# A state-space mixer: the kernel of the next piece in parts, and the projection behind the scores

## The chip, the cores and the metric

The kernel is one program on one core of a Trainium2 chip. The metric is the device time of one execution in microseconds. It is written with explicit queues: each engine (PE is TensorE, DVE VectorE, ACT ScalarE, POOL GpSimd, SP SyncE) gets its own list of instructions and waits on semaphores, so the order on an engine is the order in which the code emits it. PEld is the load of weights on TensorE, which may overlap a product.

## The reference

It builds tokens from 16 images (27 x 27 patches, one class token, 77 text tokens, 192 wide, 807 rows per image), and then adds three parts. The one that matters here is the mixer in the middle:

```python
proj = x @ w_in
gate, vraw, params = jnp.split(proj, [D_INNER, 2 * D_INNER], axis=-1)
v = silu(causal depthwise convolution of vraw, 4 taps)
bc = (v @ w_bc).reshape(Bsz, T, N_HEADS, 2, D_STATE)
Bm = _l2norm(bc[..., 0, :]); Cm = _l2norm(bc[..., 1, :])
def step(carry, inp):
    z, xs = carry
    bu = Bt[..., :, None] * ut[..., None, :]
    z = s * (z - d * a * xs + d * bu)
    xs = xs + d * z
    y = jnp.einsum('bhn,bhnp->bhp', Ct, xs)
    return ((z, xs), y)
gated = (y + D_skip * u) * silu(gate)
return gated @ w_out
```

There are 6 heads of 64 channels and 8 states. Before the mixer stands a normalisation, behind it a feed-forward layer, and at last eight experts of which each token takes two.

## The kernel before, in words

The stages follow one another with a barrier between them: tokenizer, normalise, `step_kernels`, `mixer`, feed-forward, experts, combine.

The scan is not done step by step. Time is cut into 7 pieces of 120 steps. `step_kernels` works out, for all pieces, images and heads at once, how a value put in at step s shows at step t inside the piece. In 120 steps VectorE makes a row (ring), TensorE transposes it (L586), ScalarE copies it into `stage` (L516), and SP stores it to memory in 15 groups of 8 steps (L484) as `kern_rows`, with `stage` in two halves. One piece of it is 120 x 120 x 96 values, 5,400 KB.

`mixer` works on 112 tiles, a tile being one piece of one image: the 16 images of piece 0, then those of piece 1, and so on. It is a software pipeline. A slot of it handles one tile in each of its functions, with a lag: `(3, scores)` means that the function scores works on the tile that entered three slots ago. `in_order` emits the functions of a slot in the order of its list. For TensorE the list is project (4), states_in (2), scores (3), values (0), scan (3), turned (2), gates (0), gated (3). VectorE's slot is written out in `slot` (L989): conv taps 0 and 1 (tile lag 1), output (4), sums (2), kernel_by (3), conv tap 2, unit (2), conv tap 3, skipped_in, gating and new_state (3). `mixer_turns` makes the loops: per piece four slots in a row, then a call of `boundary` (SP alone does something there), then a loop of 6 x 2 slots.

The lines that the text speaks of:
- SP: L745 loads x_t for values and gates, two slots ahead; L750 loads x; L753 loads a piece of `kern_rows` into one of the two halves of `kern`. Two pieces are loaded at the start, and the others in `boundary`, each when the half is free.
- TensorE: L1044 projection (waits for gyt), L1063 the products for B and C (waits for crt of the tile before), L1067 transposes of v, L1052 scores, L1028 values, L1076 to L1087 the scan (L1080 needs m), L1019 and L1020 transposes of B and C (need bcn and cr), L1036 gates, L1095 transposes of the gated result.
- VectorE: L987 output (needs L1044), L939 sums (needs L881), L957 m, scores times kernel (needs L1052), L946 bcn (needs the norm of GpSimd, L806 and L809), L910 scales the weights once.
- ScalarE: L848, L850 copies of B and C (bt, cm), L856 crt, L863 values, L894 gyt. GpSimd: L822 cr and br.

The scores' operands bt and cm have 48 rows (6 heads x 8 states).

Of the kernel before, what the change touches and what calls it, by code (L numbers as in the profile page):

```python
# [12 lines left out]
F32 = mybir.dt.float32  # L13
# [14 lines left out]
L = 120  # L28
CH = 7
# [12 lines left out]
CB = CH * B  # L42
ROWS = 4
KW = L + 2
FF = 768
NE = 8
HID = 512
# [375 lines left out]
class Steps:  # L423

    def __init__(self, sp, ctx):
# [3 lines left out]

        self.phi = sp.sb(ctx, "st_phi", [EP, 2, CB])

def step_kernels(nc, sp, c, params, kern_rows, steps):

# [4 lines left out]
    with sp.phase() as ctx:  # L440
# [20 lines left out]
        units = sb("units", [CB, 2, H, L])  # L461
        z_end = sb("z_end", [CB, H, KW])
        ends = sb("ends", [CB, 2, EP])
        stage = sb("stage", [L, 2, CH, TG, SEQ])
        acc = [sp.ps(ctx, f"kn_acc{i}", [128, 1024]) for i in range(2)]
        s_const, s_par, s_mem = sem("const"), sem("par"), sem("mem")
        s_prep, s_alink = sem("prep"), sem("prep_act")
# [6 lines left out]
        with nc.Block() as block:  # L474
            @block.sync
            def _(eng):
                pv = params.rearrange("(q h) (b c t) -> q c b h t", q=2, b=B, c=CH)
                for q, dst in ((0, a_raw), (1, d)):
                    for ci in range(CH):
                        eng.dma_start(dst[B * ci:B * ci + B, :, :], pv[q, ci]).then_inc(s_par, 16)  # L480
                eng.dma_start(ident[:, :], c["ident"]).then_inc(s_const, 16)
                for g in range(NGRP):
                    eng.wait_ge(s_kept, TG * g + TG)
                    eng.dma_start(kern_rows.rearrange("c s t e -> s c (t e)")[:, :, TG * SEQ * g:TG * SEQ * (g + 1)],  # L484
                                  stage[:, g % 2, :, :, :].rearrange("s c t e -> s c (t e)")).then_inc(s_store[g % 2], 16)
                for p in range(2):
                    eng.wait_ge(s_store[p], 16 * ((NGRP + 1 - p) // 2))

            @block.gpsimd
            def _(eng):  # L490
# [9 lines left out]
            @block.scalar  # L500
            def _(eng):
                eng.wait_ge(s_prep, 1)
                eng.activation(lg[:, :, :].rearrange(flat), lg[:, :, :].rearrange(flat), ACT.Exp, scale=-1.0).then_inc(s_alink, 1)
                eng.activation(d[:, :, :].rearrange(flat), d[:, :, :].rearrange(flat), ACT.Exp, scale=-1.0).then_inc(s_alink, 1)
                eng.wait_ge(s_alink, 2)
                eng.activation(lg[:, :, :].rearrange(flat), lg[:, :, :].rearrange(flat), ACT.Ln, bias=1.0).then_inc(s_alink, 1)

                def heads(n):
                    return acc[n % 2][0:L, 0:128 * H].rearrange("t (h e) -> t h e", h=H)[:, :, 0:CB]

                for t in range(L):
                    g = t // TG
                    eng.wait_ge(s_turned, t + 1)
                    if t % TG == 0 and g >= 2:
                        eng.wait_ge(s_store[g % 2], 16 * (g // 2))
# [85 lines left out]
                ins.then_inc(s_turned, 1)  # L601

def mixer_turns(eng, slot, boundary):

    half = B // 2

    def emit(c, j, q, first):  # L610
        inside = not isinstance(j, int)

        def tile(lag):
            b = 2 * j + (q - lag)
            if inside or b >= 0:
                return (c, b, (q - lag) % 2, c * half + j + (q - lag) // 2) if inside or b < B else None
            return None if first else (c - 1, B + b, (q - lag) % 2, c * half + j + (q - lag) // 2)

        slot(tile)

    def chunk(c, first=False, last=False):
        for n in range(4):
            emit(c, n // 2, n % 2, first)
        if not first and not last:
            boundary(c)
        with eng.Fori(2, half) as j:
            for q in range(2):
                emit(c, j, q, first)

    chunk(0, first=True)  # L630
# [19 lines left out]
def mixer(nc, sp, c, x_rows, xt, kern_rows, steps, x2_rows):  # L650
# [8 lines left out]
    with sp.phase() as ctx:  # L659
# [15 lines left out]
        head_col = sb("head_col", [H * NS, H])  # L675
        half = sb("half", [L, 2 * H])

        kern = sb("kern", [L, 2, L, SEQ])
        halo = sb("halo", [128, B, 3, 3])
        state = sb("state", [EP, B, DI])  # L680

# [12 lines left out]
        br = sb("br", [L, 2, EP])  # L694
        cr = sb("cr", [L, 2, EP])
        tb = sb("tb", [EP, 2, EP])
        bt = sb("bt", [H * NS, 2, L])
        cm = sb("cm", [H * NS, 2, H, L])
        crt = sb("crt", [EP, 2, L])
        m = sb("m", [L, 2, H, L])  # L700
        gy = sb("gy", [L, 2, DI])
# [25 lines left out]
        with nc.Block() as block:  # L727
            @block.sync
            def _(eng):
# [22 lines left out]
                def load_kernel(ci):  # L752
                    eng.dma_start(kern[:, bass.ds(ci % 2, 1), :, :].rearrange("s q t e -> s (q t e)"),  # L753
                                  kern_rows[bass.ds(ci, 1)].rearrange("o s t e -> s (o t e)")).then_inc(s_kern, 16)

                load_kernel(0)
                eng.wait_ge(s_kern, AHEAD + 16)
                load_kernel(1)

                def boundary(ci):  # L760
                    eng.wait_ge(e["m"], done(ci * B - 1))
                    settle(eng, sp.settled)
                    eng.wait_ge(s_kern, AHEAD + 16 * ci + 16)
                    settle(eng, sp.settled)
                    load_kernel(ci + 1)

                mixer_turns(eng, in_order((0, load_xt), (3, load_x)), boundary)

            @block.gpsimd
            def _(eng):  # L770
                eng.memset(half[:, :], -0.5).then_inc(s_mem, 1)
                eng.memset(halo[:, :, :, :], 0.0).then_inc(s_mem, 1)
                eng.memset(state[:, :, :], 0.0).then_inc(s_mem, 1)
                eng.wait_ge(s_mem, 3)
                eng.wait_ge(s_const, 16 * 10)

                def halos(ci, b, p, i):
# [58 lines left out]
                mixer_turns(eng, in_order((2, step), (2, norms), (2, weighted), (2, skipped), (0, halos)), lambda ci: None)  # L836

            @block.scalar
            def _(eng):

                eng.wait_ge(s_const, 16 * 10)

                def masked(ci, b, p, i):
# [4 lines left out]
                    eng.activation(bt[:, p, :], b_bc[0:H * NS, 128:128 + L], ACT.Copy)  # L848
                    for h in range(H):
                        ins = eng.activation(cm[:, p, h, :], b_bc[0:H * NS, 128 + L:128 + 2 * L], ACT.Copy, scale=head_col[:, h:h + 1])  # L850
                    ins.then_inc(e["cm"], 1)

                def unit_c(ci, b, p, i):
# [42 lines left out]
                def store(ci, b, p, i):  # L896
# [2 lines left out]
                    eng.dma_start(tile(x2_rows, ci, b), x2[:, p, :]).then_inc(s_store[p], 16)  # L899

                mixer_turns(eng, in_order((2, squares), (2, inputs), (1, silu), (2, masked), (2, unit_c), (0, values),
                                          (3, gated), (0, gates), (4, store)), lambda ci: None)
                for p in range(2):
                    eng.wait_ge(s_store[p], AHEAD + 16 * (NT // 2))

# [1 line left out]
            def _(eng):  # L907
# [42 lines left out]
                def kernel_by(ci, b, p, i):  # L950
                    k = ci * B + b
                    eng.wait_ge(e["smm"], done(k))
                    eng.wait_ge(e["ymm"], done(k - 2))
                    eng.wait_ge(s_kern, AHEAD + 16 * ci + 16)
# [47 lines left out]
                    other(3, gating)  # L1002
                    other(3, new_state)

                mixer_turns(eng, slot, lambda ci: None)

            @block.tensor
            def _(eng):
                eng.wait_ge(s_const, 16 * 10)
                eng.wait_ge(s_w, 2)  # L1010
                eng.wait_ge(s_mem, 3)

                def turned(ci, b, p, i):
                    k = ci * B + b
# [74 lines left out]
                def gated(ci, b, p, i):  # L1089
# [694 lines left out]
def program(nc, a, out, upto=9, keep="Internal"):  # L1784
    with ExitStack() as outer:
# [16 lines left out]
        kern_rows = nc.dram_tensor("kern_rows", (CH, L, L, SEQ), F32, kind=keep).ap()  # L1802
# [81 lines left out]
```

## Time and profile before

| what | value |
|---|---|
| three runs | 4245.76, 4245.73, 4242.68 us, median 4245.73 |
| profiled execution | 4238.62 us, span 4236.9 us |
| PE, PEld, DVE, ACT, POOL busy | 3257.4, 2660.3, 2051.2, 1140.0, 1663.9 us |
| kernel-building, 509 to 783 | DVE busy 244.43 us, PE 147.26, granted clock 0.55 |
| mixer, 797 to 2250 | PE busy 1187.05 us, DVE 805.27, granted clock 0.92 |
| of it 797 to 868 | PE 0.00 us, DMA share 0.84 |
| of it 891 to 1060 | PE 152.59 us, granted clock 1.00, DMA share 0.09 |
| of it 1060 to 1101 | PE 26.89 us, granted clock 0.83, DMA share 0.69 |

### The profile page before, as it was taken

The numbers are of one execution on the slowest core, as the hardware profiler recorded it, in microseconds if no ns is written. First come the engines' busy times: TensorE is split into PE (matmuls) and PEld (weight loads), VectorE is DVE, ScalarE is ACT, GpSimd is POOL, SyncE is SP. The second block draws the span as 40 slices with busy tenths as digits, with TensorE's granted clock in tenths as the row PEclk, the third lists the DMA queues.
The fourth block names the chain that finished last, engine by engine and source line by source line (L and its number), as shares of the span: only waits on it lengthen the run. The fifth ranks groups of instructions, "written<-read, shape, count | busy, mean of one in ns | idle before, by whom it ended". The sixth has DMA issues, their size and how long they took to land. (4 is left out here: it accounts for less than half of the span.)

```text
span 4236.9 us, 64072 instructions
## 1 busy us (share of the span) xinstructions
PE 3257.4 (77%) x17514; PEld 2660.3 (63%) x17514; DVE 2051.2 (48%) x5597; ACT 1140.0 (27%) x2983; POOL 1663.9 (39%) x2268
## 2 busy tenths in 40 slices
PE   8966464178898888889987999993999999999000
PEld 8942253156565665656665888882888888888000
DVE  1134589346565555656652666663333333333333
ACT  0023232123333333333332444441222222222000
POOL 0023244235454444445542677776011111000677
PEclk9965655589999999999997999995999999999555
DMA  6645375620312303030002333323222222221444
GB/s 199 216 142 150 91 177 117 133 51 26 74 45 52 71 25 73 25 73 24 24 22 65 81 84 85 77 72 82 78 65 83 64 84 63 63 60 53 127 136 132
DMA packets 298967, 356.59 MB, mean 84 GB/s; under 512 B 81324, under 2 KB 262317, under 8 KB 296997
## 3 DMA queue, kind: packets, MB, share of 16 engines
q1 hardware_dynamic: 223868, 235.85, 22.3%
q10 hardware_dynamic: 49937, 67.80, 4.6%
q0 software_dynamic: 25088, 52.07, 4.5%
q8 instruction: 33, 0.54, 0.1%
q14 instruction: 41, 0.34, 0.0%
HBM read 185.10 MB, written 172.26 MB: 84 GB/s over the span
## 5 line engine op out<-in xcount | busy, mean ns | idle before, releaser
L1736 POOL DMA_INDIRECT cb_f<-answers,cb_idx x224 | 226.0, 1009 | 302.3 <-DVE cb_idx L1749 233.0
L1677 PE MATMUL ex_bank<-ex_w,ex_ht 128*128 128x192 f32 x2048 | 342.9, 326 | 0.0
L1677 PEld LDWEIGHTS ex_bank<-ex_w,ex_ht 128*128 128x128 f32 x2048 | 336.0, 190 | 4.9
L1639 DVE TENSOR_TENSOR ex_ht<-ex_sil,ex_bank 128x512 f32<-128x512 f32 x256 | 176.0, 688 | 331.4 <-ACT ex_sil L1612 331.3
L1028 PE MATMUL mx_bank<-mx_xts,mx_wg 96*128 96x120 f32 x1344 | 188.5, 293 | 138.6 <-DMA mx_xts<-x_t 138.6
L928 DVE SCALAR_TENSOR_TENSOR mx_cv<-mx_vb,mx_cw,mx_cv 128x120 f32<-128x120 f32 x1008 | 293.4, 344 | 0.0
L1612 ACT ACTIVATE ex_sil<-ex_bank 128x512 f32<-128x512 f32 x256 | 153.3, 599 | 516.2 <-PE ex_bank L1666 516.2
L1028 PEld LDWEIGHTS mx_bank<-mx_xts,mx_wg 96*128 96x128 f32 x1344 | 167.8, 201 | 195.5 <-issue 195.5
L586 PE MATMUL kn_acc<-kn_ident,kn_ring 112*120 112x112 f32 x726 | 148.6, 376 | 168.0 <-DVE kn_ring L568 151.5
L809 POOL TENSOR_TENSOR mx_rn<-mx_rs,mx_half 120x12 f32<-120x12 f32 x112 | 257.4, 2298 | 21.0 <-POOL mx_rs L806 21.0
L1247 POOL DMA_INDIRECT slots<-ff_z,ff_sidx x224 | 227.8, 1017 | 96.1 <-issue 81.8
L1588 POOL DMA_DIRECT2D ex_w<-in_w x8 | 6.5, 815 | 628.9 <-PE ex_bank L1677 627.6
L1629 DVE CAST ex_zt_head<-ex_bank 128x512 fp32r<-128x512 f32 x128 | 82.4, 686 | 339.1 <-PE ex_bank L1650 339.1
L586 PEld LDWEIGHTS kn_acc<-kn_ident,kn_ring 112*120 112x120 f32 x726 | 115.0, 202 | 201.9 <-DVE kn_ring L568 143.2
L1448 PE MATMUL ff_bank<-ff_w,ff_gt 128*120 128x192 f32 x1344 | 237.0, 339 | 0.0
L1044 PE MATMUL mx_bank<-mx_wout,mx_gyt 128*120 128x192 f32 x672 | 140.9, 347 | 122.2 <-ACT mx_gyt L894 122.2
L957 DVE TENSOR_TENSOR mx_m<-mx_bank,mx_kern 120x360 f32<-120x360 f32 x224 | 163.8, 771 | 143.4 <-PE mx_bank L1052 142.3
L1448 PEld LDWEIGHTS ff_bank<-ff_w,ff_gt 128*120 128x120 f32 x1344 | 231.9, 193 | 0.0
L1661 PE MATMUL ex_bank<-ex_zt_rest,ex_w_low_head 128*128 128x512 f32 x512 | 205.5, 401 | 5.4 <-issue 5.4
L925 DVE TENSOR_SCALAR mx_cv<-mx_vb,mx_cw 128x120 f32<-128x120 f32 x336 | 76.5, 283 | 269.9 <-ACT mx_vb L863 269.9
L875 ACT ACTIVATE mx_vt<-mx_cv 128x360 f32<-128x360 f32 x112 | 56.4, 503 | 537.6 <-DVE mx_cv L928 537.6
L1665 PE MATMUL ex_bank<-ex_zt_rest,ex_w_high 128*128 128x512 f32 x512 | 200.3, 391 | 0.0
(228 smaller groups left out, 7872.4 us busy)
## 6 DMA issues: line engine op xcount, KB each, us to landing
kern_rows<-kn_stage SPq DMA_DIRECT2D x15, 2520.0 KB, 14.4
mx_kern<-kern_rows SPq DMA_DIRECT2D x7, 5400.0 KB, 30.8
slots<-tk_zeros ACTq DMA_DIRECT2D x8, 3072.0 KB, 11.3
ex_z<-slots SPq DMA_DIRECT2D x64, 384.0 KB, 3.8
answers<-ex_ans SPq DMA_DIRECT2D x64, 384.0 KB, 2.4
nm_h<-h_rows SPq DMA_DIRECT2D x28, 360.0 KB, 4.2
x_rows<-nm_x ACTq DMA_DIRECT2D x28, 360.0 KB, 4.7
x_t<-nm_xts ACTq DMA_DIRECT2D x28, 360.0 KB, 5.1
```

Of the source, the lines that this page charges most:

```text
L586: ins = eng.transpose(acc[n % 2][0:L, 128 * h:128 * h + CB], src(h), ident[0:CB, 0:CB])
L809: eng.tensor_tensor(rn[:, p, :], rs[:, p, :], half[:, :], ALU.pow).then_inc(e["rn"], 1)
L928: ins = eng.scalar_tensor_tensor(cv[:, p, f, :], vb[:, p, f, tap:tap + L], cw[:, f, tap:tap + 1], cv[:, p, f, :], ALU.mult, ALU.add)
L957: ins = eng.tensor_tensor(m[:, p, 3 * part:3 * part + 3, :], b_s[part][0:L, 0:3 * L].rearrange("q (h t) -> q h t", h=3), kv.rearrange("q h ...
L1028: mm = eng.matmul(b_v[:, L * f:L * f + L], wg[:, kk, DI + 128 * f:DI + 128 * f + 128], xts[:, p, kk, :], start=(kk == 0), stop=(kk == 1))
L1247: eng.indirect_dma_start(out=slots[:, :], out_offset=IndirectOffsetOnAxis(ap=sidx[:, p, k, j:j + 1], axis=0), in_=z[:, p, j, :], in_offset ...
L1448: ins = eng.matmul(o, gt[:, p, f, L * j:L * j + L], w2[:, f, :], start=(f == 0), stop=(f == NF - 1))
L1639: eng.tensor_tensor(ht[:, p, f, :], sil[:, f % 2, :], bank[3 + 2 * (f % 2)][:, :], ALU.mult).then_inc(e["h"], 1)
L1661: eng.matmul(o, w_low[0][:, px, cols], zts[1][:, p, 0, :], start=True, stop=False)
L1665: eng.matmul(o, w_high[:, px, cols], zts[1][:, p, 1, :], start=False, stop=False)
L1677: ins = eng.matmul(o, ht[:, p, f, 128 * j:128 * j + 128], w2[:, px, f, :], start=(f == 0), stop=(f == NH - 1))
L1736: eng.indirect_dma_start(out=f[:, p, k, j, :], out_offset=None, in_=answers[:, :], in_offset=IndirectOffsetOnAxis(ap=idx[:, p, k, j:j + 1] ...
```

## The change

- `kern` is made in `Steps`, so that it lives through both stages. `step_kernels` puts its `stage` into the second half of it, stores piece 0 of each group straight into the first half (L489 of the changed kernel), and pieces 1 to 6 to memory.
- The mixer loads no kernel at its start. In the twelve looped slots of each piece SP loads a twelfth (10 of the 120 t) of the next piece's kernel, behind its two other loads. `boundary` is gone.
- bt and cm get 96 rows, of which rows 48 to 95 are zeroed once by GpSimd, so the scores multiply 96 rows instead of 48.
- TensorE's list begins with states_in and scores, and project follows.

```diff
-        stage = sb("stage", [L, 2, CH, TG, SEQ])
+        stage = steps.kern[:, 1, :, :].rearrange("s t e -> s (t e)")[:, 0:2 * CH * TG * SEQ].rearrange(
+            "s (p c t e) -> s p c t e", p=2, c=CH, t=TG)
...
                     eng.wait_ge(s_kept, TG * g + TG)
+                    eng.dma_start(steps.kern[:, 0, TG * g:TG * (g + 1), :].rearrange("s t e -> s (t e)"),
+                                  stage[:, g % 2, 0, :, :].rearrange("s t e -> s (t e)")).then_inc(s_store[g % 2], 16)
                     eng.dma_start(kern_rows.rearrange("c s t e -> s c (t e)")[:, :, TG * SEQ * g:TG * SEQ * (g + 1)],
-                                  stage[:, g % 2, :, :, :].rearrange("s c t e -> s c (t e)")).then_inc(s_store[g % 2], 16)
+                                  stage[:, g % 2, 1:CH, :, :].rearrange("s c t e -> s c (t e)")).then_inc(s_store[g % 2], 16)
...
     def chunk(c, first=False, last=False):
         for n in range(4):
             emit(c, n // 2, n % 2, first)
-        if not first and not last:
-            boundary(c)
         with eng.Fori(2, half) as j:
             for q in range(2):
                 emit(c, j, q, first)
+                if ahead is not None and not last:
+                    ahead(c, 2 * j + (q - 4))
...
-        bt = sb("bt", [H * NS, 2, L])
-        cm = sb("cm", [H * NS, 2, H, L])
+        bt = sb("bt", [EP, 2, L])
+        cm = sb("cm", [EP, 2, H, L])
...
-                load_kernel(0)
-                eng.wait_ge(s_kern, AHEAD + 16)
-                load_kernel(1)
-
-                def boundary(ci):
+                def load_kernel(ci, n):
                     eng.wait_ge(e["m"], done(ci * B - 1))
                     settle(eng, sp.settled)
-                    eng.wait_ge(s_kern, AHEAD + 16 * ci + 16)
+                    eng.wait_ge(s_kern, AHEAD + 16 * (L // PT) * ci)
                     settle(eng, sp.settled)
-                    load_kernel(ci + 1)
+                    eng.dma_start(kern[:, bass.ds((ci + 1) % 2, 1), bass.ds(n * PT, PT), :].rearrange("s q t e -> s (q t e)"),
+                                  kern_rows[bass.ds(ci, 1), :, bass.ds(n * PT, PT), :].rearrange("o s t e -> s (o t e)")).then_inc(s_kern, 16)
...
+                eng.memset(bt[:, :, :], 0.0).then_inc(s_mem, 1)
+                eng.memset(cm[:, :, :, :], 0.0).then_inc(s_mem, 1)
...
-                mixer_turns(eng, in_order((4, project), (2, states_in), (3, scores), (0, values), (3, scan), (2, turned), (0, gates),
-                                          (3, gated)), lambda ci: None)
+                mixer_turns(eng, in_order((2, states_in), (3, scores), (4, project), (0, values), (3, scan), (2, turned), (0, gates),
+                                          (3, gated)))
```

TensorE's order in a looped slot of the mixer before; wout and gyt are the projection's operands, wbc and vt those of states_in, cm and bt those of the scores:

```order
L1044 MATMUL mx_bank<-mx_wout,mx_gyt 120x192 x3
L1059 REGISTER_ALU
L1063 MATMUL mx_bank<-mx_wbc,mx_vt 120x96 x3
L1067 MATMUL mx_bank<-mx_ident,mx_vt 120x128 x3
L1052 MATMUL mx_bank<-mx_cm,mx_bt 120x360 x2
L1025 REGISTER_ALU
L1028 MATMUL mx_bank<-mx_xts,mx_wg 128x120 x6
```

And the same slot in the changed kernel, whose lines stand five further down:

```order
L1064 REGISTER_ALU
L1068 MATMUL mx_bank<-mx_wbc,mx_vt 120x96 x3
L1072 MATMUL mx_bank<-mx_ident,mx_vt 120x128 x3
L1057 MATMUL mx_bank<-mx_cm,mx_bt 120x360 x2
L1049 MATMUL mx_bank<-mx_wout,mx_gyt 120x192 x3
L1030 REGISTER_ALU
L1033 MATMUL mx_bank<-mx_xts,mx_wg 128x120 x6
```

The projection has moved from the head of the slot to behind the scores; the rest of the slot, and VectorE's slot, are as they were.

SP's order before, in a middle piece: the end of its four first slots, the load of the kernel, and the start of the loop.

```order
L745 DMA mx_xts<-x_t 96x2x120
L750 ISA
L750 DMA mx_xin<-x_rows 120x192
L763 REGISTER_ALU
L753 ISA
L753 REGISTER_ALU
L753 DMA mx_kern<-kern_rows 120x11520
L626 UNCONDITIONAL_BRANCH
```

SP's order in the changed kernel, one slot of the loop in a middle piece (st_kern is the same tile as mx_kern):

```order
L753 DMA mx_xts<-x_t 96x2x120
L757 ISA
L758 ISA
L758 DMA mx_xin<-x_rows 120x192
L764 ISA
L766 ISA x2
L766 DMA st_kern<-kern_rows 120x960
```

The one load of 11,520 values per row between two slots has become a load of 960 values per row in each looped slot, behind the load of x.

## Rows read from the trace of the kernel before

**Rows 1.** Waits of PE in the mixer: us in total, times, longest.

```profile
PE mx_bank L1028 <- DMA mx_xts<-x_t: 138.6, 6, 81.9
PE mx_bank L1044 <- ACT mx_gyt L894: 122.2, 112, 2.0
```

**Rows 2.** Timeline of the mixer's start: start us, us, engine, line, idle before.

```profile
804.55 33.30 SPq L753 DMA_DIRECT2D mx_kern<-kern_rows  x2
...
809.92 1.14 DVE L910 TENSOR_SCALAR mx_wg<-mx_wg,mx_n 96x768 f32<-96x768 f32 x2 [28.06 <-DMA mx_dskip<-in_d_skip]
...
868.50 2.89 PE L1028 MATMUL mx_bank<-mx_xts,mx_wg 96*128 96x120 f32 x12 [81.85 <-DMA mx_xts<-x_t]
```

**Rows 3.** Transfers by line: count, KB each, median us to landing.

```profile
kern_rows<-kn_stage SPq DMA_DIRECT2D x15, 2520.0 KB, 14.4
mx_kern<-kern_rows SPq DMA_DIRECT2D x7, 5400.0 KB, 30.8
...
mx_xts<-x_t SPq DMA_DIRECT2D x112, 90.0 KB, 2.4
```

**Rows 4.** Waits of the kernel-building stage, 500 to 790.

```profile
ACT kn_stage L516 <- DMA kern_rows<-kn_stage: 18.6, 4, 7.8
```

**Rows 5.** Timeline of SP at the second piece's fourth slot.

```profile
1062.39 0.36 SPq L753 DMA_DIRECT2D mx_kern<-kern_rows  x1
1066.74 0.61 SPq L745 DMA_DIRECT2D mx_xts<-x_t  x1
```

**Rows 6.** Timeline of DVE, its bcn in the 2nd, 17th and 110th tile.

```profile
893.16 0.24 DVE L946 TENSOR_TENSOR mx_bcn<-mx_bank,mx_rn 120x96 f32<-120x96 f32 x1
...
1062.51 0.24 DVE L946 TENSOR_TENSOR mx_bcn<-mx_bank,mx_rn 120x96 f32<-120x96 f32 x1
...
2193.03 0.24 DVE L946 TENSOR_TENSOR mx_bcn<-mx_bank,mx_rn 120x96 f32<-120x96 f32 x1
```

**Rows 7.** Timeline of one ordinary slot's head.

```profile
1055.62 0.27 ACT L856 ACTIVATE mx_crt<-mx_bank 96x120 f32<-96x120 f32 x1
...
1056.12 0.48 ACT L894 ACTIVATE mx_gyt<-mx_bank 128x360 f32<-128x360 f32 x1
...
1056.65 0.93 PEld L1044 LDWEIGHTS mx_bank<-mx_wout,mx_gyt 128*120 128x120 f32 x6 [1.32 <-ACT mx_gyt L894]
...
1057.56 0.77 PEld L1063 LDWEIGHTS mx_bank<-mx_wbc,mx_vt 128*120 128x120 f32 x6
...
1058.12 0.36 DVE L987 TENSOR_TENSOR mx_x<-mx_bank,mx_xin 120x192 f32<-120x192 f32 x1 [0.21 <-PE mx_bank L1044]
...
1058.75 0.89 PEld L1052 LDWEIGHTS mx_bank<-mx_cm,mx_bt 48*120 48x120 f32 x4 [0.17 <-issue]
...
1060.15 1.42 PEld L1028 LDWEIGHTS mx_bank<-mx_xts,mx_wg 96*128 96x128 f32 x12 [0.51 <-issue]
```

**Rows 8.** Timeline behind a late sum, where the norm's chain runs alone.

```profile
1094.13 0.36 DVE L987 TENSOR_TENSOR mx_x<-mx_bank,mx_xin 120x192 f32<-120x192 f32 x1 [13.65 <-DMA x_rows<-mx_x]
...
1094.86 1.44 DVE L957 TENSOR_TENSOR mx_m<-mx_bank,mx_kern 120x360 f32<-120x360 f32 x2 [0.21 <-issue]
...
1097.64 0.26 DVE L946 TENSOR_TENSOR mx_bcn<-mx_bank,mx_rn 120x96 f32<-120x96 f32 x1 [0.58 <-POOL mx_rn L809]
...
1098.17 0.64 POOL L822 TENSOR_TENSOR mx_cr<-mx_bcn,st_coef 120x48 f32<-120x48 f32 x2 [0.56 <-DVE mx_bcn L946]
```

**Rows 9.** Timeline of two ordinary slots: cr, the products with m, and turned.

```profile
1063.02 0.86 POOL L822 TENSOR_TENSOR mx_cr<-mx_bcn,st_coef 120x48 f32<-120x48 f32 x2 [1.00 <-DVE mx_bcn L946]
...
1073.31 1.44 PEld L1080 LDWEIGHTS mx_bank<-mx_u,mx_m 120*120 120x120 f32 x12 [0.26 <-DVE mx_m L957]
...
1075.73 0.10 PEld L1019 LDWEIGHTS mx_bank<-mx_ident,mx_bcn 120*48 120x48 f32 x1 [0.16 <-issue]
```

**Rows 10.** Timeline of PE's loads in the fourth slot, which has no projection.

```profile
885.17 0.14 PEld L1019 LDWEIGHTS mx_bank<-mx_ident,mx_bcn 120*48 120x48 f32 x2 [2.62 <-issue]
...
887.90 1.18 PEld L1063 LDWEIGHTS mx_bank<-mx_wbc,mx_vt 128*120 128x120 f32 x6 [0.61 <-issue]
```

More of the change, by code:

```diff
@@ L44 @@
 KW = L + 2
+PT = 10
 FF = 768
@@ L431, in __init__ @@
         self.phi = sp.sb(ctx, "st_phi", [EP, 2, CB])
+        self.kern = sp.sb(ctx, "st_kern", [L, 2, L, SEQ])
 def step_kernels(nc, sp, c, params, kern_rows, steps):
@@ L483, in _ @@
                     eng.wait_ge(s_kept, TG * g + TG)
+                    eng.dma_start(steps.kern[:, 0, TG * g:TG * (g + 1), :].rearrange("s t e -> s (t e)"),
+                                  stage[:, g % 2, 0, :, :].rearrange("s t e -> s (t e)")).then_inc(s_store[g % 2], 16)
                     eng.dma_start(kern_rows.rearrange("c s t e -> s c (t e)")[:, :, TG * SEQ * g:TG * SEQ * (g + 1)],
-                                  stage[:, g % 2, :, :, :].rearrange("s c t e -> s c (t e)")).then_inc(s_store[g % 2], 16)
+                                  stage[:, g % 2, 1:CH, :, :].rearrange("s c t e -> s c (t e)")).then_inc(s_store[g % 2], 16)
                 for p in range(2):
-                    eng.wait_ge(s_store[p], 16 * ((NGRP + 1 - p) // 2))
+                    eng.wait_ge(s_store[p], 32 * ((NGRP + 1 - p) // 2))
             @block.gpsimd
@@ L514, in _ @@
                     if t % TG == 0 and g >= 2:
-                        eng.wait_ge(s_store[g % 2], 16 * (g // 2))
+                        eng.wait_ge(s_store[g % 2], 32 * (g // 2))
                     eng.activation(stage[:, g % 2, :, t % TG, :].rearrange("s c (h b) -> s h c b", h=H),
@@ L601, in _, with mixer_turns @@
                 ins.then_inc(s_turned, 1)
-def mixer_turns(eng, slot, boundary):
+def mixer_turns(eng, slot, ahead=None):
     half = B // 2
@@ L676, in mixer @@
         half = sb("half", [L, 2 * H])
-        kern = sb("kern", [L, 2, L, SEQ])
+        kern = steps.kern
         halo = sb("halo", [128, B, 3, 3])
@@ L750, in load_x @@
                     eng.dma_start(xin[:, p, :], tile(x_rows, ci, b)).then_inc(s_xin[p], 16)
-                def load_kernel(ci):
-                    eng.dma_start(kern[:, bass.ds(ci % 2, 1), :, :].rearrange("s q t e -> s (q t e)"),
-                                  kern_rows[bass.ds(ci, 1)].rearrange("o s t e -> s (o t e)")).then_inc(s_kern, 16)
-                load_kernel(0)
-                eng.wait_ge(s_kern, AHEAD + 16)
-                load_kernel(1)
-                def boundary(ci):
+                def load_kernel(ci, n):
                     eng.wait_ge(e["m"], done(ci * B - 1))
                     settle(eng, sp.settled)
-                    eng.wait_ge(s_kern, AHEAD + 16 * ci + 16)
+                    eng.wait_ge(s_kern, AHEAD + 16 * (L // PT) * ci)
                     settle(eng, sp.settled)
-                    load_kernel(ci + 1)
-                mixer_turns(eng, in_order((0, load_xt), (3, load_x)), boundary)
+                    eng.dma_start(kern[:, bass.ds((ci + 1) % 2, 1), bass.ds(n * PT, PT), :].rearrange("s q t e -> s (q t e)"),
+                                  kern_rows[bass.ds(ci, 1), :, bass.ds(n * PT, PT), :].rearrange("o s t e -> s (o t e)")).then_inc(s_kern, 16)
+                mixer_turns(eng, in_order((0, load_xt), (3, load_x)), load_kernel)
             @block.gpsimd
@@ L773, in _ @@
                 eng.memset(state[:, :, :], 0.0).then_inc(s_mem, 1)
-                eng.wait_ge(s_mem, 3)
+                eng.memset(bt[:, :, :], 0.0).then_inc(s_mem, 1)
+                eng.memset(cm[:, :, :, :], 0.0).then_inc(s_mem, 1)
+                eng.wait_ge(s_mem, 5)
                 eng.wait_ge(s_const, 16 * 10)
@@ L834, in skipped @@
                                       dskip[:, :].unsqueeze(2).to_broadcast([L, H, P]), ALU.mult).then_inc(e["ud"], 1)
-                mixer_turns(eng, in_order((2, step), (2, norms), (2, weighted), (2, skipped), (0, halos)), lambda ci: None)
+                mixer_turns(eng, in_order((2, step), (2, norms), (2, weighted), (2, skipped), (0, halos)))
             @block.scalar
@@ L841, in _ @@
                 eng.wait_ge(s_const, 16 * 10)
+                eng.wait_ge(s_mem, 5)
                 def masked(ci, b, p, i):
@@ L847, in masked @@
                     eng.wait_ge(e["smm"], done(k - 2))
-                    eng.activation(bt[:, p, :], b_bc[0:H * NS, 128:128 + L], ACT.Copy)
+                    eng.activation(bt[0:H * NS, p, :], b_bc[0:H * NS, 128:128 + L], ACT.Copy)
                     for h in range(H):
-                        ins = eng.activation(cm[:, p, h, :], b_bc[0:H * NS, 128 + L:128 + 2 * L], ACT.Copy, scale=head_col[:, h:h + 1])
+                        ins = eng.activation(cm[0:H * NS, p, h, :], b_bc[0:H * NS, 128 + L:128 + 2 * L], ACT.Copy, scale=head_col[:, h:h + 1])
                     ins.then_inc(e["cm"], 1)
@@ L901, in _ @@
                 mixer_turns(eng, in_order((2, squares), (2, inputs), (1, silu), (2, masked), (2, unit_c), (0, values),
-                                          (3, gated), (0, gates), (4, store)), lambda ci: None)
+                                          (3, gated), (0, gates), (4, store)))
                 for p in range(2):
@@ L953, in kernel_by @@
                     eng.wait_ge(e["ymm"], done(k - 2))
-                    eng.wait_ge(s_kern, AHEAD + 16 * ci + 16)
+                    eng.wait_ge(s_kern, AHEAD + 16 * (L // PT) * ci)
                     for part in range(2):
@@ L1003, in slot @@
                     other(3, new_state)
-                mixer_turns(eng, slot, lambda ci: None)
+                mixer_turns(eng, slot)
             @block.tensor
@@ L1010, in _ @@
                 eng.wait_ge(s_w, 2)
-                eng.wait_ge(s_mem, 3)
+                eng.wait_ge(s_mem, 5)
                 def turned(ci, b, p, i):
@@ L1801, in program @@
             return
-        kern_rows = nc.dram_tensor("kern_rows", (CH, L, L, SEQ), F32, kind=keep).ap()
+        kern_rows = nc.dram_tensor("kern_rows", (CH - 1, L, L, SEQ), F32, kind=keep).ap()
         with ExitStack() as ctx:
```

## The prediction

> **What bounds the kernel now.** I read the waits by engine first, then the timeline at the three places that they point to (the mixer's start, the step from one piece to the next, one ordinary slot), and the list of transfers for their sizes. The change touches only the kernel-building stage and the mixer, so the other stages stand as they are.
>
> The waits of TensorE in the mixer have two large entries [rows 1]. The first is 138.6 us in six waits, one of 81.9 us, of the value projection L1028 for the transfer of x_t. The other is 122.2 us in 112 waits, one per slot, of the output projection L1044 for ScalarE's copy L894.
>
> The first entry is not about x_t itself: that transfer is 90 KB and lands in 2.4 us by the median [rows 3]. It stands behind a kernel load of 5,400 KB that takes 30.8 us [rows 3]. At the start SP issues kernel loads one after the other from 804.55, and the first product starts at 868.50, though the scaled weights are ready when VectorE has finished L910 at 809.92 + 1.14 = 811.06 [rows 2]. At a piece's fourth slot the load of the next piece goes out at 1062.39 and x_t at 1066.74, behind it [rows 5]; VectorE's sum then waits 13.65 us for a transfer too [rows 8].
>
> What a step between pieces costs is read from VectorE's L946, which runs once per slot: 893.16 to 1062.51 are 15 slots without a load, 11.29 us each. From 893.16 to 2193.03 there are 108 slots in 1299.87 us; 108 x 11.29 = 1219.3 [rows 6]. So the five steps cost 80.6 us together, 16.1 each, with the slow clock after each gap in it.
>
> Inside a slot the chain is this [rows 7]: ScalarE copies crt at 1055.62 (0.27 us) and gyt at 1056.12 (0.48), and TensorE, which needs gyt for its first product in the slot, has been without a weight load for 1.32 us when it starts at 1056.65.
>
> **Part 1, the first piece on chip and no load ahead of x_t: -57.4 us.** After the change nothing stands on SP between the constants and the first x_t. That is issued where the first kernel load was, at 804.55, and lands 2.4 us later [rows 2, 3], before the weights are ready at 811.06. First product then instead of 868.50: 57.4 us. The two added memsets on GpSimd run beside the constants' transfers, which VectorE waited 28.06 us for [rows 2]; without that cover they would add their own length, of which these rows say nothing; up to 811.06 it is hidden. The pipeline's filling is the same as before.
>
> **Part 2, the next piece in twelve parts: -80.6 us.** A part is 450 KB, a twelfth of 30.8 us or 2.6 us of the queue's time; with a small transfer's 2.4 us as its latency about 5 us [rows 3]. SP issues it behind the load of x, two slots ahead of use, when L987 is done, and the next x_t goes out 5 to 8 us after that (L987 at 1058.12 and x_t at 1066.74 now [rows 5, 7], L987 later by two or three then), so it finds the queue nearly or wholly empty. The part's first wait (m of the last tile of the piece before) is over by then: m runs in the third slot and the first part goes out while TensorE is in that slot or the next. Its second wait is for parts that were issued four slots earlier. Both are free, and what is behind them on SP (x_t) has more than a slot of room. I cost this at the whole 80.6 us as gain, with 70 as its lower end if the parts graze x_t or x.
>
> **Part 3, the kernel-building stage: +2 us.** The same 2,520 KB per group now go as 360 KB on chip and 2,160 KB to memory, with one more issue. The stage is bound by VectorE but for the first groups, where ScalarE waits 18.6 us in four waits for the buffer [rows 4]. An issue costs about 0.4 us (rows of SP: 0.36, [rows 5]); four groups and the tail give 2. Bounds: -3 if writes that stay on chip are quicker, +8 if each of the waits lengthens by a seventh of 14.4 us [rows 3, 4].
>
> **Part 4, the slot's new order: about 0.** This is the part on which I had to choose. TensorE's slot now begins with L1063, which needs crt, not gyt. It may start 0.7 us earlier (crt ends at 1055.89, gyt at 1056.60 [rows 7]). But the projection L1044 now ends later in the slot, and VectorE's queue is in order: `output` (L987, needs L1044) stands ahead of `sums` (L939), and on sums hangs GpSimd's norm, then L946, L822, and TensorE's L1019. So I walk that loop, from the slot's start S:
> - S to L1052: 1.19 (1057.56 to 1058.75); L1052 to what follows it: 1.40 (1058.75 to 1060.15); L1044 to L987: 1.47 (1056.65 to 1058.12) [rows 7]. Sum 4.06.
> - L987 to L946 with nothing else in the way: 3.51 (1094.13 to 1097.64); to L822: 0.53 (1098.17) [rows 8]; L822: 0.64 [rows 8] to 0.86 [rows 9]; semaphore 0.05 (gyt's end 1056.60 to L1044 at 1056.65 [rows 7]).
> - L1019 to the next slot's L1063, where no projection stood between: 2.73 (885.17 to 887.90) [rows 10].
>
> That is 11.52 to 11.74 with today's scores. The scores at full height take something off. Around L1052 (48 rows) TensorE's weight loads idle 0.17 us before and 0.51 behind [rows 7]. I take 0.36 of the 0.68 off as what another product of this width would not show, and get 11.16 to 11.38, against 11.29 now. I use 11.30, so +1 us over 108 slots. The bounds are 10.84 (all 0.68 off, the short L822) and 11.74 (nothing off, the long one). The second chain, through m, is shorter: L987 to L957 0.73, its 1.44, 0.05, L1080 to L1019 2.42 [rows 8, 9], in all 3.70 + 4.64 + 2.73 = 11.07. The projection's waits of 1.09 us that go are thus given back: TensorE will wait for m at L1080 and for cr at L1019 instead.
>
> **Sum.** The profiled execution took 4238.6 us (span 4236.9 and 1.7 around it). 4238.6 - 57.4 - 80.6 + 2 + 1 = 4103.6. The median of the runs, 4245.7, is 7.1 above the profiled one; carried over: 4111.
>
> **The rivals.**
> - A, the forecast (73%): slot 11.1 to 11.5. Time 4090 to 4133.
> - B, the reorder pays (9%): the slot is set by TensorE's own work. Then it is 11.29 - 0.71 - 0.36 = 10.2, 108 x 1.07 = 116 us less, 3995; half of it 4050. For it: TensorE is the busiest engine. Against it: L987's place in VectorE's queue, which the order leaves as it was; the loop above can't be shorter than its hops.
> - C, the order costs (15%): full height gives nothing and L822 takes its longer time, slot 11.74, 108 x 0.44 = 48 us more, 4159. For it: 0.86 is what the ordinary slots show [rows 9], and nothing in the trace shows the scores at 96 rows.
> - D, slower than before (3%): the parts hold x_t on SP's queue. A part in 72 slots; for the kernel to be slower each must hold the slot by over 138/72 = 1.9 us. x_t would have to come more than its spare slot late, so a part would have to occupy the queue for over 10 us, against 2.6 worked out. The Trainium skill ("DMA: Bandwidth & Descriptors", Anatomy of one DMA) gives about 2.0 us fixed for each transfer; as an estimate by it, twelve parts bring 24 us of latency per piece, all of which lies beside other work as long as nobody waits for a part at once.
> - That the change does not do what it says is covered by D: x_t would still be late once in a piece.
>
> **How the numbers follow.** A and the halves of B and C next to it make the range: 4082 (slot 11.1 and the kernel stage 3 us quicker, the median's surplus not carried over) to 4155 (slot 11.7). About 0.2% is what a measurement of this kernel can tell from no change, 8.5 us. A, B and C are all far beyond it: faster 0.97. D splits into 0.01 same and 0.02 slower.
>
> **What would show it.** L1028's waits for x_t: one at the start, ending near 811, and none after. L946 at even intervals through the pieces' borders. The 1.09 us wait in front of L1044 gone, a shorter one for crt in front of L1063. VectorE waiting about 1.6 us in each slot in front of L987, its idle time named as L1044's; GpSimd's norm some 2 us later in the slot; TensorE waiting in front of the products of m and at L1019. The weight load behind the scores without its 0.51 us. I am wrong if the slot is outside 11.1 to 11.5: below, L987 is not what the loop hangs on; above, the full height gave nothing. A late x_t in any slot refutes part 2.

## The result, and the profile after

The changed kernel takes 4040.36 us (median of four runs, 4035.27 to 4045.72) against 4244.20 us for the kernel before (four runs, 4233.53 to 4245.76). The ratio is 0.9525 with a 95% interval of 0.9502 to 0.9548. Forecast were 4111 us and a range of 4082 to 4155. The direction was right; the gain is 204 us where 133 to 135 were forecast, and the time lies outside the range.

The profiled execution took 4035.27 us, its span is 4033.3. The mixer starts as forecast. Timeline of its start in the kernel after (start us, us, engine, line, idle before), which answers to [rows 2]:

```profile
802.32 1.32 SPq L753 DMA_DIRECT2D mx_xts<-x_t  x2
806.77 1.15 DVE L915 TENSOR_SCALAR mx_wg<-mx_wg,mx_n 96x768 f32<-96x768 f32 x2 [26.61 <-DMA mx_dskip<-in_d_skip]
...
808.01 1.39 PE L1033 MATMUL mx_bank<-mx_xts,mx_wg 96*128 96x120 f32 x5 [22.88 <-DVE mx_wg L915]
```

x_t goes out right behind the constants, and the first product waits for the scaled weights, not for x_t: 808.01 for 868.50.

Transfers by line after (count, KB each, median us to landing), beside [rows 3]:

```profile
kern_rows<-st_kern SPq DMA_DIRECT2D x15, 2160.0 KB, 13.2
st_kern<-kern_rows SPq DMA_DIRECT2D x72, 450.0 KB, 4.1
...
mx_xts<-x_t SPq DMA_DIRECT2D x112, 90.0 KB, 2.4
```

A part lands in 4.1 us (forecast: about 5). The waits of PE and PEld in the mixer after (us in total, times, longest) against [rows 1]:

```profile
PE mx_bank L1068 <- ACT mx_crt L861: 37.3, 110, 1.4
...
PE mx_bank L1085 <- DVE mx_m L962: 24.1, 55, 1.3
PE mx_bank L1033 <- DVE mx_wg L915: 22.9, 1, 22.9
```

```profile
PEld mx_bank L1085 <- DVE mx_m L962: 92.9, 111, 1.9
PEld mx_bank L1024 <- issue: 67.0, 114, 3.5
PEld mx_bank L1068 <- ACT mx_crt L861: 39.2, 76, 0.6
```

No product waits for x_t. The 122.2 us in front of the projection are gone, and in their place stand a shorter wait for crt and the two new ones that the forecast named, for m and in front of L1024.

One slot of the kernel after, timeline, beside [rows 7 to 9]:

```profile
1003.18 0.13 PEld L1024 LDWEIGHTS mx_bank<-mx_ident,mx_bcn 120*48 120x48 f32 x2 [0.67 <-issue]
...
1003.72 0.27 ACT L853 ACTIVATE mx_bt<-mx_bank 48x120 f32<-48x120 f32 x1 [0.20 <-PE mx_bank L1025]
...
1003.88 1.58 ACT L855 ACTIVATE mx_cm<-mx_bank,mx_head_col 48x120 f32<-48x120 f32 x6
...
1005.34 0.27 ACT L861 ACTIVATE mx_crt<-mx_bank 96x120 f32<-96x120 f32 x1
...
1005.68 0.70 PEld L1068 LDWEIGHTS mx_bank<-mx_wbc,mx_vt 128*120 128x120 f32 x6 [0.62 <-issue]
...
1006.65 0.90 PEld L1057 LDWEIGHTS mx_bank<-mx_cm,mx_bt 96*120 96x120 f32 x4
...
1007.67 1.14 PEld L1049 LDWEIGHTS mx_bank<-mx_wout,mx_gyt 128*120 128x120 f32 x6
...
1009.15 0.36 DVE L992 TENSOR_TENSOR mx_x<-mx_bank,mx_xin 120x192 f32<-120x192 f32 x1 [1.55 <-PE mx_bank L1049]
...
1012.65 0.26 DVE L951 TENSOR_TENSOR mx_bcn<-mx_bank,mx_rn 120x96 f32<-120x96 f32 x1 [0.82 <-POOL mx_rn L813]
...
1013.17 0.64 POOL L826 TENSOR_TENSOR mx_cr<-mx_bcn,st_coef 120x48 f32<-120x48 f32 x2 [0.56 <-DVE mx_bcn L951]
...
1013.89 0.14 PEld L1024 LDWEIGHTS mx_bank<-mx_ident,mx_bcn 120*48 120x48 f32 x2 [0.62 <-issue]
```

The loop of the forecast is there with every wait: VectorE waits 1.55 us for the projection in front of L992, then 0.82 us for the norm in front of L951, and TensorE's L1024 starts when cr is done. From there to the next slot the way leads through ScalarE's copies of bt, cm and crt, and L1068 waits for the last of them. Only the loop goes round faster than I had it. The loads around the scores show no idle time of their own any more.

The third and the last tile's L951 in the kernel after, timeline of DVE:

```profile
850.64 0.26 DVE L951 TENSOR_TENSOR mx_bcn<-mx_bank,mx_rn 120x96 f32<-120x96 f32 x1 [0.80 <-POOL mx_rn L813]
...
2032.45 0.26 DVE L951 TENSOR_TENSOR mx_bcn<-mx_bank,mx_rn 120x96 f32<-120x96 f32 x1 [1.65 <-POOL mx_rn L813]
```

That is 109 slots in 1181.81 us, 10.84 each, through all six borders between pieces. The same two tiles of the kernel before were 1310.85 us apart, of which 109 slots of 11.29 are 1230.6 and the five steps 80.2:

```profile
904.70 0.25 DVE L946 TENSOR_TENSOR mx_bcn<-mx_bank,mx_rn 120x96 f32<-120x96 f32 x1
...
2215.55 0.25 DVE L946 TENSOR_TENSOR mx_bcn<-mx_bank,mx_rn 120x96 f32<-120x96 f32 x1
```

### The profile page after: what moved, and what is told of

Same layout as the page of the kernel before. It is cut to its first block and busy times, and to the rows that moved or that the text cites. A ratio compares the mean times of both kernels' runs of the same rounds, so it can differ in the third digit from the quotient of the medians.

```text
span 4033.3 us, 64478 instructions
## 1 busy us (share of the span) xinstructions
PE 3230.5 (80%) x17514; PEld 2622.0 (65%) x17514; DVE 2047.3 (51%) x5597; ACT 1130.1 (28%) x2983; POOL 1641.1 (41%) x2270
## 5 line engine op out<-in xcount | busy, mean ns | idle before, releaser
L1085 PEld LDWEIGHTS mx_bank<-mx_u,mx_m 120*120 120x120 f32 x1344 | 150.7, 186 | 93.5 <-DVE mx_m L962 92.9
L1667 PE MATMUL ex_bank<-ex_zt_head,ex_w_low_rest 128*128 128x512 f32 x512 | 200.2, 391 | 0.0
L1668 PE MATMUL ex_bank<-ex_zt_head,ex_w_low_head 128*128 128x512 f32 x512 | 200.1, 391 | 0.0
L267 PE MATMUL tk_acc<-tk_w_main,tk_main 128*111 128x192 f32 (+1 forms) x896 | 184.7, 329 | 18.9 <-DMA tk_posrow<-in_pos 15.8
L1671 PE MATMUL ex_bank<-ex_zt_head,ex_w_high 128*128 128x512 f32 x512 | 199.6, 390 | 0.0
```

Of the source, the lines that this page charges most:

```text
L1667: eng.matmul(o, w_low[1][:, px, cols], zts[0][:, p, 0, :], start=False, stop=False)
L1668: eng.matmul(o, w_low[0][:, px, cols], zts[0][:, p, 0, :], start=False, stop=False)
L1671: ins = eng.matmul(o, w_high[:, px, cols], zts[0][:, p, 1, :], start=False, stop=True)
```

## The account of the two profiled executions

| stretch | before | after | difference | forecast |
|---|---|---|---|---|
| up to the first product of the mixer | 868.50 | 808.01 | -60.5 | -55.4 |
| from there to the third tile's bcn | 36.2 | 42.6 | +6.4 | 0 |
| third to last bcn, 109 slots | 1310.9 | 1181.8 | -129.0 | -79.6 |
| last bcn to the last output | 22.9 | 12.7 | -10.2 | 0 |
| last output to the end | 1998.5 | 1988.2 | -10.3 | 0 |
| span | 4236.9 | 4033.3 | -203.6 | -135.0 |

The miss of 68.6 us is for the most part the third row: 49.4 us. The two small rows around it go with TensorE's clock. Windows of the kernel after (busy us of PE, PEld, DVE, ACT, POOL, then granted clock, DMA share, GB/s), where the pipeline fills:

```profile
819.00:825.00 6.00, 2.68 (x23) 2.50 (x23) 2.05 (x8) 1.35 (x5) 4.02 (x7) 0.99 0.12 31
825.00:843.00 18.00, 17.41 (x54) 11.95 (x53) 6.58 (x19) 5.96 (x22) 6.17 (x12) 0.53 0.15 38
843.00:1015.00 172.00, 164.42 (x944) 117.44 (x943) 114.46 (x320) 64.89 (x219) 89.13 (x159) 1.00 0.22 58
2032.00:2047.00 15.00, 9.99 (x51) 6.30 (x49) 5.53 (x11) 2.72 (x10) 2.49 (x6) 1.00 0.07 18
```

And the last tiles of the kernel before:

```profile
2215.00:2240.00 25.00, 20.40 (x59) 12.94 (x59) 6.27 (x12) 2.72 (x10) 2.06 (x6) 0.53 0.04 10
```

And the late output (an experiment below) while it fills:

```profile
824.00:830.90 6.90, 5.35 (x17) 3.92 (x18) 2.83 (x11) 3.68 (x13) 2.95 (x10) 0.51 0.06 13
```

TensorE starts the mixer at the lower level (1.2 GHz), rises to 2.4 GHz and falls again during or just after a wait of 2.5 to 3.5 us for cr in the third slot (L1024). All ten kernels of this document do that. They differ in how long the clock stays down: 17.1 us in the changed kernel (825.9 to 843.0) and in the one with 64 rows, 3.4 to 6.9 us in the other eight, 3.4 in the kernel before. From the first product to the third tile's bcn it is 42.6 and 43.0 us in the two with the long fall, and 35.0 to 37.0 in the others, so the long fall cost some 6 us. The changed kernel with 80 rows has the short one (36.3 us), so it is not tied to the change. At the end it was the kernel before that ran at the lower level.

The stages behind the mixer are the same code. In them the stretch from the feed-forward's first transpose to the experts' first took 676.0 us before and 664.6 after, and 660 to 677 in the kernels below. No edit orders these times, but the mean granted clock of the stretch does: 0.91 before and 0.92 after, and in the kernels below 0.90 in the longest (676.9 us, the late output) and 0.92 in the shortest (660.0, the 80 rows). Ten of the 204 us are of this kind. What makes the clock differ from one kernel to another stays open.

## The experiments

Each is the changed kernel with the edit shown, unless the text says otherwise. "Slot" is the mean distance of VectorE's bcn from tile to tile where no load stands between.

**The height alone undone.**

```diff
-        bt = sb("bt", [EP, 2, L])
-        cm = sb("cm", [EP, 2, H, L])
+        bt = sb("bt", [H * NS, 2, L])
+        cm = sb("cm", [H * NS, 2, H, L])
```

> The changed kernel with bt and cm at 48 rows again. Theory 1, that the shorter slot (10.84 us against 11.29) comes from the scores' full height alone: behind L1068 to L1049 0.59 us come back (S to scores 1.19 for 0.98, scores to the next product 1.40 for 1.02), the loop through L992 takes it in full, slot 11.4, some 64 us more than the changed kernel, about 4100 us. Theory 2, that it comes from the order (TensorE no longer waits for gyt at the slot's head): at most 15 us more, slot 11.0 or less.

Measured: 4082.56 us, ratio to before 0.9638 (0.9606 to 0.9670), slot 11.22. That is theory 1 in its sign and two thirds of its size: 0.38 us per slot come back, not 0.59. The loads of this kernel's slot show where:

```profile
1016.27 0.70 PEld L1068 LDWEIGHTS mx_bank<-mx_wbc,mx_vt 128*120 128x120 f32 x6 [0.61 <-ACT mx_crt L861]
1016.98 0.30 PEld L1072 LDWEIGHTS mx_bank<-mx_ident,mx_vt 128*120 128x120 f32 x3
1017.46 0.89 PEld L1057 LDWEIGHTS mx_bank<-mx_cm,mx_bt 48*120 48x120 f32 x4 [0.17 <-issue]
1018.85 0.93 PEld L1049 LDWEIGHTS mx_bank<-mx_wout,mx_gyt 128*120 128x120 f32 x6 [0.51 <-issue]
```

From L1068 to L1049 it is 2.58 us for 1.99 with full height, 0.59 more. But part of that is that the projection's load comes early while its product, as I read it, still waits for the scores to stream: with 96 rows the load leads the product by 0.30 us (1007.67 and 1007.97), with 48 they start together. Product to product, L1068 to L1049, it is 2.59 us (1016.27 to 1018.86) for 2.26 (1005.71 to 1007.97): 0.33. In the mean of the slots between 860 and 2000 us the stretch of the loop that holds the scores, from the slot's start to VectorE's L992, is 3.95 us here and 3.58 in the changed kernel. The other hops are the same within 0.01, so the whole difference of the slot lies there.

**The order alone undone.**

```diff
-                mixer_turns(eng, in_order((2, states_in), (3, scores), (4, project), (0, values), (3, scan), (2, turned), (0, gates),
+                mixer_turns(eng, in_order((4, project), (2, states_in), (3, scores), (0, values), (3, scan), (2, turned), (0, gates),
```

> The changed kernel with TensorE's old order (projection first), scores at 96 rows, loads in parts. Theory 1: the slot is TensorE's own again plus the wait for gyt, 11.29 less 0.59, 10.7 us, the same as the changed kernel or 15 us faster. Theory 2: slot 11.2 or more, 40 us or more slower than the changed kernel, with the 1.09 us wait in front of the projection back.

Measured: 4046.21 us, ratio 0.9540 (0.9515 to 0.9566), slot 10.95. Theory 2 falls: with the old order and the 1.1 us wait for gyt back in every slot (122.8 us in 112 waits), the kernel is within the runs' spread of the changed one. The order is worth 0.11 us per slot. Theory 1's slot of 10.7 was again 0.25 too low, since it took the loads' 0.59 us for the products'.

With the kernel before (11.29) this makes a square of four: 48 rows and projection first 11.29, 48 rows and projection behind 11.22, 96 rows and projection first 10.95, 96 rows and projection behind 10.84. Height 0.34 to 0.38, order 0.07 to 0.11, and the two add up.

**VectorE's output behind m.**

```diff
                     conv(tile(1), (0, 1))
-                    other(4, output)
                     other(2, sums)
                     other(3, kernel_by)
+                    other(4, output)
```

> The changed kernel with VectorE's output (L992) moved behind sums and kernel_by. Theory 3, that the slot hangs on the loop projection, L992, sums, GpSimd's norm, bcn, cr, L1024: sums and the norm start about 2.4 us earlier, neither m nor cr is waited for, the slot falls to TensorE's own work plus the return through crt, 7.1 + 2.5 = 9.6 to 9.9 us, 100 to 130 us less than the changed kernel. Rival: the slot is set by TensorE and ScalarE anyway, then within 20 us of the changed kernel.

Measured: 3974.52 us, ratio 0.9360 (0.9329 to 0.9391), slot 10.24, 66 us less than the changed kernel where 100 to 130 were expected. The loop through L992 did set the slot; without it 0.60 us per slot go, and the waits for m and cr with them. It is not the 9.6 to 9.9 expected. From the load of L1024 to the load of L1068 it is 2.78 us here, not 2.48. Timeline of this kernel's weight loads:

```profile
1000.12 0.10 PEld L1024 LDWEIGHTS mx_bank<-mx_ident,mx_bcn 120*48 120x48 f32 x1 [0.16 <-issue]
...
1000.44 0.10 PEld L1024 LDWEIGHTS mx_bank<-mx_ident,mx_bcn 120*48 120x48 f32 x1 [0.22 <-issue]
1000.55 0.12 PEld L1025 LDWEIGHTS mx_bank<-mx_ident,mx_cr 120*96 120x96 f32 x1
...
1002.90 0.70 PEld L1068 LDWEIGHTS mx_bank<-mx_wbc,mx_vt 128*120 128x120 f32 x6 [0.61 <-ACT mx_crt L861]
```

And of its products:

```profile
1000.44 0.37 PE L1024 MATMUL mx_bank<-mx_ident,mx_bcn 120*48 120x120 f32 x2
...
1002.90 0.87 PE L1068 MATMUL mx_bank<-mx_wbc,mx_vt 128*120 128x96 f32 x6 [0.39 <-ACT mx_crt L861]
...
1010.70 0.37 PE L1024 MATMUL mx_bank<-mx_ident,mx_bcn 120*48 120x120 f32 x2
```

The first weight load of L1024 stands 0.32 us ahead of its product here (1000.12 and 1000.44), and 0.03 us ahead in the kernel after, where TensorE waited for it (1003.18 and 1003.21). From the load of L1024 to what follows L1025 it is therefore 0.24 us there and 0.53 here. Counted from product to product the way from L1024 to L1068 is the same: 2.46 us here (1000.44 to 1002.90), 2.50 in the kernel after (1003.21 to 1005.71). What the expectation had too small is the other term, 7.1 us for TensorE's own work. From L1068's product to the next L1024's it is 7.80 us, with nothing waited for between them (1002.90 to 1010.70), and 7.80 + 2.46 = 10.26 is this slot.

**One load per piece again.** The first piece stays on chip; the load of 5,400 KB goes out at the fourth slot of pieces 0 to 5.

```diff
         for n in range(4):
             emit(c, n // 2, n % 2, first)
+        if ahead is not None and not last:
+            ahead(c)
...
-                if ahead is not None and not last:
-                    ahead(c, 2 * j + (q - 4))
...
```

The counts that SP and VectorE wait for are fitted to one load per piece.

> The changed kernel with the next piece's kernel loaded at once, at the fourth slot of pieces 0 to 5, not in twelve parts. If the parts are what removed the steps' cost: six steps of 16 us, 96 us more, about 4135 us, with waits for x_t of some 12 us each. Rival, that most of a step's cost before was something else (the slow clock, the late sums): 60 us or less.

Measured: 4139.28 us, ratio 0.9759 (0.9733 to 0.9784); 98.9 us above the changed kernel's median, 16.5 for each of six steps, against 96 expected. TensorE's wait for x_t is back. It is 12.4 us of the 16.5; behind it the granted clock is at 0.50 for some 20 us in each step (1034.8 to 1055.3 in the second), and what of the rest is due to that is not measured.

```profile
PE mx_bank L1033 <- DMA mx_xts<-x_t: 74.2, 6, 12.9
```

**The scores first**, on top of the late output.

```diff
-                mixer_turns(eng, in_order((2, states_in), (3, scores), (4, project), (0, values), (3, scan), (2, turned), (0, gates),
+                mixer_turns(eng, in_order((3, scores), (2, states_in), (4, project), (0, values), (3, scan), (2, turned), (0, gates),
```

> The kernel with VectorE's output late, and TensorE's slot now begins with the scores (tile lag 3), then states_in, projection. Theory: with the output late, a slot is TensorE's own work and a wait of 0.4 to 0.6 us for ScalarE's crt; the scores need only cm, which ScalarE has done one copy (0.27 us) earlier, so the slot falls from 10.24 to about 10.0 us, 25 us less, about 3950 us. Rival: sums now start 1.2 us later, the norm's loop (pow, bcn, cr) becomes the last to end again, and the slot stays at 10.2 or grows to 10.5.

Measured: 3948.32 us, ratio 0.9321 (0.9306 to 0.9337), slot 10.08. That is 26 us less than with the late output alone, as expected. This is the fastest version, 92 us below the changed kernel. TensorE's first load of the slot waits 0.46 us for cm, and starts 0.17 us after ScalarE has begun the next copy, crt. VectorE's bcn waits for the norm again, in all 112 tiles (in 2 with the late output alone), so the norm's loop is close behind:

```profile
1008.38 0.27 ACT L861 ACTIVATE mx_crt<-mx_bank 96x120 f32<-96x120 f32 x1
1008.55 0.89 PEld L1057 LDWEIGHTS mx_bank<-mx_cm,mx_bt 96*120 96x120 f32 x4 [0.46 <-ACT mx_cm L855]
```

**How high is high enough: 64 and 80 rows.** bt and cm with 64 and with 80 rows, the rest as in the changed kernel (`sb("bt", [64, 2, L])` and so on).

> The changed kernel with bt and cm at 64 rows. If what costs is a change between a half-height and a full-height array (64 rows or fewer against more), the slot is that of the 48-row kernel, 11.22 us, with the idle 0.17 and 0.51 us around the scores. Rival, that any step in the number of rows costs in proportion: a slot of about 11.1.

> The changed kernel with bt and cm at 80 rows. Half or full height: the slot is that of the 96-row kernel, 10.84 us, no idle time around the scores. Rival, in proportion: about 10.95.

Measured, one run each: 4083.41 us and slot 11.24 at 64 rows; 4024.28 us and slot 10.83 at 80. The slot is read from over a hundred tiles of each run, the total time from one run alone. The step lies between 64 and 80 rows and there is nothing in proportion. Weight loads at 64 rows:

```profile
1011.90 0.30 PEld L1072 LDWEIGHTS mx_bank<-mx_ident,mx_vt 128*120 128x120 f32 x3
1012.38 0.89 PEld L1057 LDWEIGHTS mx_bank<-mx_cm,mx_bt 64*120 64x120 f32 x4 [0.17 <-issue]
1013.77 0.93 PEld L1049 LDWEIGHTS mx_bank<-mx_wout,mx_gyt 128*120 128x120 f32 x6 [0.51 <-issue]
```

At 80 rows:

```profile
1010.70 0.30 PEld L1072 LDWEIGHTS mx_bank<-mx_ident,mx_vt 128*120 128x120 f32 x3
1010.97 0.90 PEld L1057 LDWEIGHTS mx_bank<-mx_cm,mx_bt 80*120 80x120 f32 x4
1011.99 1.14 PEld L1049 LDWEIGHTS mx_bank<-mx_wout,mx_gyt 128*120 128x120 f32 x6
```

**The kernel before with full height and nothing else.**

```diff
-        bt = sb("bt", [H * NS, 2, L])
-        cm = sb("cm", [H * NS, 2, H, L])
+        bt = sb("bt", [EP, 2, L])
+        cm = sb("cm", [EP, 2, H, L])
...
```

As in the changed kernel, GpSimd zeroes both tiles once and ScalarE copies into their first 48 rows.

> The kernel before with nothing changed but bt and cm at 96 rows. If the height gives the same alone as beside the other parts (11.29 to 10.95 with the projection first), 109 slots x 0.34 us = 37 us less than before, with the five steps and the late start still there: ratio 0.991. Rival, that the height pays only once the loads are in parts: ratio 0.997 or more.

Measured: 4194.10 us, ratio 0.9892 (0.9875 to 0.9909), 43.6 us below the median of before on the same chip, where 37 were expected; the intervals between bcn alternate between 10.85 and 11.05, so the slot is 10.95. The height pays the same alone.

## Why the prediction was wrong, point by point

**Part 1 (first piece on chip)** was right: 57.4 forecast. Up to the first product 60.5 us went, of which 2.2 came before the mixer began.

**Part 2 (twelve parts)** was right and is shown: undoing it costs 98.9 us for six steps, 16.5 each, where 16.1 were read from before. No product waited for x_t. Rival D is out. It cites 2.0 us per transfer. The Trainium skill ("DMA: Bandwidth & Descriptors", Anatomy of one DMA) fits that to transfers that GpSimd issues, and these are issued by SyncE. Here a part of 450 KB took 4.1 us to land, and no sum rests on the 2.0.

**Part 3 (kernel-building)** was forecast at +2 and is about -2: the mixer's memset of its state stands at 795.57 for 797.79. Not tested apart.

**Part 4 (the slot)** is the step that failed. The prediction put 11.16 to 11.38, took 11.30 and gave 11.1 to 11.5 as likely; measured are 10.84, 0.46 below, times 109 slots 50 us. The mechanism was the right one, and the late output showed that it was. The forecast itself had said that a slot below 11.1 would mean that the loop does not hang on L987 (now L992). That reading was wrong: the slot came out below, and still the loop hung on the projection, L992, the norm, cr and L1024. What was wrong is the length of its hops:
- The way from L1024 to the next slot's L1068 was taken as 2.73 from the fourth slot [rows 10]. That slot ran at the lower clock level from 885.30 on (the row below; granted clock 0.50). At full clock and behind a wait it is 2.50 and 2.48 (1003.18 to 1005.68, 1013.89 to 1016.37). Of the 0.25 us too much, 0.22 lie in TensorE's products before ScalarE's copy of bt: from the load to that copy it was 0.76 (885.17 to 885.93), and is 0.54 at full clock (1003.18 to 1003.72).
- L822 was counted up to 0.86 [rows 9] with 0.05 behind it; the kernel after has 0.64, and 0.72 to L1024. VectorE waits for the norm in front of bcn in 111 of the 112 tiles of the kernel after, and in all of them L826 takes the short value, as in [rows 8]. But the late output has the short value in 101 of its 112 tiles too, and bcn waits in 2 of them, so what sets it is not shown. About 0.1 too much.
- From the slot's start to L992 it is 3.47 in one slot and 3.71 in the next, mean 3.59, against 3.70. 0.1 too much.

The window of the kernel before in which that fourth slot ran:

```profile
885.30:888.70 3.40, 3.40 (x10) 2.07 (x10) 0.48 (x3) 2.66 (x11) 1.51 (x6) 0.50 0.00 0
```

With the hops as measured in these two slots the sum is 3.59 + 3.50 + 0.52 + 0.72 + 2.49 = 10.82, and the slot is 10.84. In the mean of the slots between 860 and 2000 us the hops are 3.58, 3.51, 0.52, 0.71 and 2.52, in sum 10.84.

**The 0.36 us for full height** was right: 0.34 and 0.38 measured. It was the number that I had least ground for, a choice out of 0.68, and that it fits so closely is luck. The Trainium skill ("TensorEngine Tiling (Array Packing)", Key Properties and Tiling Modes) has row tiles of 64 rows and a drain when the mode changes. The runs agree on where the step lies: 64 rows cost what 48 do, and at 80 the idle times are gone. That the idle time is a drain no run shows by itself. Its statement that a product of few rows takes as long as a full one ("TensorE: Matmul & The Clock Gate", Why this matters for your kernels) agrees with the rows as far as they tell the product from its neighbours (its weight loads take 0.89 us at 48 and 64 rows, 0.90 at 80 and 96), and says nothing of those neighbours, which is where the 0.36 us were.

**The rivals.** C has fallen: the full height does give its share. B, that the slot would be TensorE's own work at 10.2, is not what happened, since TensorE waits for m and cr in nearly every slot; its half, 4050, came nearer than the forecast, by another mechanism.

**What the range left out.** The slot's low bound was 10.84 in the text of part 4, the value measured, and then A was narrowed to 11.1 and the range with it. That the bound and the measured slot agree is a coincidence: the bound took off all 0.68 us of the idle loads, of which 0.34 to 0.38 came, and kept the slow fourth slot's 2.73. Nor is the range's low end, 4082, what its note says: a slot of 11.1 and no surplus give 4082 by themselves, and a kernel stage of -3 instead of +2 makes it 4077. The tail of the mixer and the stages behind it, 20 us in the two profiled executions, had no term at all.

## What to carry to other kernels

Take each hop of a loop that is about to become the last to end from a place where the clock was at its full level, and count from product to product and not from weight load to weight load. Here a hop read at the lower clock level was a tenth too long, and one read from an early load 0.3 us; over a hundred slots that is tens of microseconds. When work is moved behind something, look what stands behind its reader in the other engine's queue: here the order that took away a wait of 1.09 us gave 0.11, and moving one VectorE instruction gave 0.60 more. And where a product of 64 rows or fewer stands between taller ones, try filling it up with zero rows: to 80 or 96 rows it took 0.34 to 0.41 us off each slot here.

## What the runs showed of the hardware that I had not expected

- With scores in f32 of 48 or 64 rows between products of 96 and 128 a slot is 0.34 to 0.41 us longer than with 80 or 96 rows. Around them the weight loads idle 0.17 and 0.51 us; with 80 or 96 rows they don't.
- From the first small weight load (L1024) to the load behind L1025 it is 0.24 us when TensorE had waited for it, and 0.53 us when it had not, because the load then stands 0.32 us ahead of its product. From product to product the way is the same.
- In the filling of the pipeline the clock fell to the lower level at the same wait for cr in all ten kernels, and stayed there 17.1 us in two of them and 3.4 to 6.9 us in eight (the interval from the second tile's bcn to the third's is 16.94 us in the changed kernel, 9.81 with the late output). What decides it stays open.
- The same code behind the mixer took 660.0 to 676.9 us in ten kernels; at a mean granted clock of 0.92 it was 660.0, at 0.90 it was 676.9.
